# One reordering of two instruction queues in a decoder kernel, in the first block of each batch

## The edit

In steps with n == 0 in which an FFN is under way (23 of the 99 steps), TensorE turns the FFN's input after the heads and not before them; ScalarE makes the FFN's reciprocal deviations before it copies the turned queries to SBUF and not after; and it makes the queries' reciprocal norms after the two squares of the keys and not before them. Nothing is added or removed.

```diff
--- before.py
+++ after.py
@@ -706,12 +706,12 @@
                     pe.wait_ge(w1_loaded, 16 * (f // 4 + 1))
                     pe.wait_ge(ffn_input, f + 1)
                     hid(0, bank_f)
-                if f is not None and n == 0:
-                    turn_tokens(f)
                 if d:
                     pe.wait_ge(heads_copied, g - 2)
                     turn(bank_y, heads, 0, 4).then_inc(heads_turned, 1)
                     turn(bank_y, heads, 4, 8).then_inc(heads_turned, 1)
+                if f is not None and n == 0:
+                    turn_tokens(f)
                 if f is not None and n == 1:
                     pe.wait_ge(hidden_gated, 3 * f + 1)
                     hid(1, bank_f)
@@ -1012,6 +1012,8 @@
                         A(k_t[:, 4 * half:4 * half + 4, 32 + 128 * par:160 + 128 * par], bank_y[:, half, :].rearrange('p (c t) -> p c t', t=128), ACT.Copy).then_inc(k_turned_copied, 1)
                 if f is not None and n == 1:
                     gelu(f, 2, bank_f)
+                if f is not None and n == 0:
+                    inverse(f)
                 if b:
                     act.wait_ge(q_turned, g)
                     A(q_t[:, :, :], turned(bank_z), ACT.Copy).then_inc(q_turned_copied, 1)
@@ -1019,17 +1021,19 @@
 
                         act.wait_ge(k_turned_copied, 2 * g)
                         A(k_t[:, :, 0:32], k_t[:, :, 256:288], ACT.Copy).then_inc(keys_carried, 1)
-                if f is not None and n == 0:
-                    inverse(f)
                 if f is not None and n == 1:
                     nc.scalar.preload_act_table_set(LNEXP)
+                late = f is not None and n == 0
+                if a and not late:
+                    invert_norms(g, 0)
                 if a:
-                    invert_norms(g, 0)
                     for half in range(2):
                         act.wait_ge(k_projected, 2 * g + 1 + half)
                         if due(g):
                             act.wait_ge(k_sums, g)
                         A(squares[:, 1, 512 * half:512 * half + 512], bank_y[:, half, :], ACT.Square).then_inc(k_squared, 1)
+                if a and late:
+                    invert_norms(g, 0)
                 if c:
                     act.wait_ge(probs_turned, g - 1)
                     if due(g - 2):
```

## The program it belongs to

```python
def attn_layer(x, Wqkv, qs, ksc, Wo):
    q, k, v = heads(x @ Wqkv)                  # 16 heads of 64
    q = l2norm(q) * qs
    k = l2norm(k) * ksc
    q = q * cos * scale + rotate_half(q) * sin * scale
    k = k * cos / scale + rotate_half(k) * sin / scale
    out = local_attention(q, k, v)             # windows of 32, own and previous
    return out @ Wo

def ffn_layer(x, g, bln, W1, b1, W2, b2):
    mu = x.mean(-1, keepdims=True)
    var = ((x - mu) ** 2).mean(-1, keepdims=True)
    xn = (x - mu) / jnp.sqrt(var + 1e-05) * g + bln
    a, gate = jnp.split(xn @ W1 + b1, 2, -1)
    return a * jax.nn.gelu(gate, approximate=False) @ W2 + b2

for i in range(6):
    x = attn_layer(shift_tokens(x), ...) + x
    x = ffn_layer(shift_tokens(x), ...) + x
```

## Where the time went without the edit

| what | value |
|---|---|
| median of 3 runs | 2067.36 us (2065.05 to 2070.86) |
| the profiled execution, its own time | 2071.8 us |
| span of its profile | 2070.0 us |
| TensorE busy (matmuls) | 1947.8 us, 94% |
| VectorE busy | 1449.9 us, 70% |
| ScalarE busy | 1371.7 us, 66% |
| GpSimd busy | 1087.3 us, 53% |
| chain that ended last | TensorE 73%, ScalarE 10%, VectorE 10%, issue 6% |
| granted TensorE clock, mean | 0.988 |

### Profiler output for the unedited kernel

The page is one execution under the profiler, slowest core; times in us unless marked ns, Lnnn a source line. Parts: engine busy times, 40 slices in busy tenths (PEclk is TensorE's granted clock), DMA queues, the critical chain, the costliest instruction groups (busy, mean ns, idle before and its releaser), DMA issues.

```text
span 2070.0 us, 75204 instructions
## 1 busy us (share of the span) xinstructions
PE 1947.8 (94%) x32520; PEld 1179.6 (57%) x32520; DVE 1449.9 (70%) x2239; ACT 1371.7 (66%) x2197; POOL 1087.3 (53%) x709
## 2 busy tenths in 40 slices
PE   8989897689999999999999999999999999999987
PEld 5655655355555555555555555565555555555553
DVE  1454545677787778777877777777777787778773
ACT  5565564466777667766776677767766777677763
POOL 1000000497666666666666666666666666666650
PEclk9999998799999999999999999999999999999998
DMA  3000001032223222232222323222332223222220
GB/s 118 2 1 1 2 21 31 22 83 64 63 64 94 74 74 63 64 94 74 73 64 65 82 75 81 74 65 75 85 80 73 65 62 95 74 74 63 64 64 21
DMA packets 82214, 128.39 MB, mean 62 GB/s; under 512 B 17247, under 2 KB 28125, under 8 KB 81885
## 3 DMA queue, kind: packets, MB, share of 16 engines
q1 hardware_dynamic: 81884, 123.59, 23.1%
HBM read 21.81 MB, written 1.05 MB: 11 GB/s over the span
## 4 chain that ended last, share of the span: by engine, by line
PE 73%; ACT 10%; DVE 10%; issue 6%; DMA 0%; ACTq 0%; SPq 0%; DVEq 0%
PE ps L619 13%; PE ps L623 13%; PE ps L645 9%; PE ps L704 7%; PE ps L696 6%; PE ps L689 6%; PE ps L429 4%; PE ps L669 3%; PE ps L628 3%; PE ps L632 2%; DVE work L1287 2%; DVE work L1106 2%; PE ps L525 2%; PE ps L443 1%; ACT work L1000 1%
## 5 line engine op out<-in xcount | busy, mean ns | idle before, releaser
L1457 POOL TENSOR_TENSOR work<-work,RS 128x1024 f32<-128x1024 f32 x192 | 365.6, 1904 | 385.8 <-ACT RS L971 384.7
L1101 DVE TENSOR_TENSOR work<-ps,work 128x512 f32<-128x512 f32 (+1 forms) x288 | 247.9, 861 | 265.7 <-ACT work L1032 228.6
L623 PEld LDWEIGHTS ps<-ident,work 128*128 128x128 f32 x3072 | 344.1, 141 | 118.6 <-issue 90.0
L623 PE MATMUL ps<-ident,work 128*128 128x128 f32 x3072 | 392.8, 275 | 14.6 <-ACT work L1000 11.2
L1476 POOL TENSOR_TENSOR work<-work 128x1024 f32<-128x1024 f32 x96 | 226.0, 2354 | 108.8 <-DVE work L1106 108.8
L1042 ACT ACTIVATE work<-work 128x1024 f32<-128x1024 f32 x96 | 101.6, 1058 | 268.3 <-DVE work L1216 268.3
L1468 POOL TENSOR_TENSOR work<-work 128x1024 f32<-128x1024 f32 x96 | 227.3, 2368 | 52.6 <-DVE work L1106 52.6
L1106 DVE TENSOR_TENSOR work<-ps,work 128x512 f32<-128x512 f32 (+1 forms) x288 | 247.4, 859 | 0.0
L1170 DVE TENSOR_REDUCE SS<-work 128x16 f32<-128x1024 f32 x192 | 231.6, 1206 | 0.0
L696 PEld LDWEIGHTS ps<-work 64*32 64x32 f32 x12288 | 135.0, 105 | 146.0 <-issue 133.3
L619 PE MATMUL ps<-WQ,XS 128*128 128x512 f32 x384 | 189.3, 616 | 8.0 <-issue 4.3
(11 more groups left out here) (185 smaller groups left out, 3094.0 us busy)
## 6 DMA issues: line engine op xcount, KB each, us to landing
work<-work SPq DMA_DIRECT2D x576, 128.0 KB
work<-work SPq DMA_DIRECT2D x336, 64.0 KB
WQ<-in_wqkv SPq DMA_DIRECT2D x6, 512.0 KB, 3.6
WK<-in_wqkv SPq DMA_DIRECT2D x6, 512.0 KB, 4.1
WV<-in_wqkv SPq DMA_DIRECT2D x6, 512.0 KB, 4.2
WO<-in_wo SPq DMA_DIRECT2D x6, 512.0 KB, 3.9
work<-ZR SPq DMA_DIRECT2D x48, 64.0 KB
W<-in_w SPq DMA_DIRECT2D x6, 341.0 KB, 3.5
```

What stands on the lines that cost most here:

```text
L623: m = nc.tensor.transpose(flat(R)[:, t * 128:t * 128 + 128], src[:, t * 128:t * 128 + 128], ident[:, :])
L1101: V.tensor_tensor(h16(cos_part[:, j, cols]), h16(src), rotary_tabs[:, at:at + 64].unsqueeze(1).broadcast_to([PARTS, heads_in, 64]), ALU.mu ...
L1457: U.tensor_tensor(h16(qk_norm[:, j, :]), h16(cos_part[:, j, :]), inv_norms[:, j, :].unsqueeze(2).broadcast_to([PARTS, 16, 64]), ALU.mult). ...
```

## Expected

With n == 0 the engines hand the work round, and VectorE's wait for the FFN's deviations was taken to delay each of 23 steps. Removing it gains 23 x 0.48 = 11 us: 2056.5 us, range 2050 to 2065 us.

## Measured

The kernel needs nearly the same time, 0.19% less.

| | before | after |
|---|---|---|
| median of 22 runs each | 2069.82 us (2065.05 to 2073.44) | 2065.41 us (2061.92 to 2070.92) |
| ratio | | 0.9981, 95% interval 0.9973 to 0.9988 |
| span of the profiled execution | 2070.0 us | 2065.4 us |

The change makes the kernel 4.4 us faster, where about 11 were forecast, and the time lies just outside the range. The profiled span is 4.6 us shorter, but that agreement is partly chance: 2.9 us of it lie ahead of the first score maximum (406.5 us before, 403.6 us after), and 1.7 us are lost again from there to the maximum of step 7, both in work that the change does not touch.

The account below looks back on a forecast made before the run.

Parts of the forecast that it names:

- VectorE waited for the FFN's deviations before its normalisation: Before the FFN's normalisation, VectorE idles 0.62 us for the reciprocal deviations, 13.9 us in 23 steps; the change removes it.
- The keys' squares started early enough: In n == 0 steps the keys' squares start near 1056.7 and the first is done near 1057.2, before normalising ends near 1057.5.
- The later norms of the queries: The queries' norms come about 1 us later, at no cost, since GpSimd has 1.54 us idle before its next sum.
- The forecast sum: Over the 23 changed steps, 23 x 0.48 = 11 us gained, out of 13.9 us at most from the wait itself.
- the next step follows from the earlier maxima and weighing without a fixed point: After each changed step: maxima and weighing come about 0.5 us earlier, and nothing fixed in time holds the next step back.
- The other side: Queries' copy behind the deviations releases scores up to 0.3 us later in 23 steps: 2074 us; slower by over 0.3%: 0.06.

## Review

### Why the prediction was wrong

**The main cause.** The new order gains about 11 us, and some 6 to 7 us of it are given back because TensorE stands still more while its next block of 256 instructions has not arrived. Fillers (TensorE products that nobody reads) show it, as they shift where the blocks end. With fillers that let all blocks end at harmless places and stand away from the changed steps, the change took the kernel from 2088.5 to 2077.9 us, 10.6 us; without fillers it gained 4.4 us, and its trace has 7.2 us more of such stops (21.7 instead of 14.5 us), 6.0 of them in the steps with n == 0, which were changed. With fillers right ahead of the changed steps the gain was 26.4 us with harmless ends (the fillers had made the removed wait longer there). With 66 filler instructions fewer ahead of the first step, which put the end of a block into the second half of the scores of every changed step, it was 0.1 us (2120.4 and 2120.3 us), and that stop had grown from 0.62 to 1.19 us per step.

**What held.** VectorE waited for the FFN's deviations before its normalisation, 13.9 us in 23 places (3.6 of them in the last), and now waits 1.0 us. The keys' squares started early enough behind the queries' copy. The later norms of the queries cost nothing, as GpSimd had room: its idle time before the keys' sum fell from 1.54 to 0.16 us in the step looked at. The forecast sum took 0.48 us for each of the 23 steps. That was a mean of two kinds: 0.71 us where the number f of the FFN is even, 0.30 us where it is odd, as VectorE arrives later there (it adds the attention's output in four pieces and not in two) and had waited only 0.22 us and not 0.62. With blocks ending harmlessly the mean over the 23 steps was 16.23 - 15.75 = 0.49 us (to rounding), so the size was right as a mean, though not for either kind.

**The step that failed** is the sentence that the next step follows from the earlier maxima and weighing without a fixed point, so that the gains of all 23 steps add up. There is such a point: the arrival of TensorE's instructions. The sentence rested on the semaphores alone; TensorE's idle time under "issue", 13.3 us in front of the score matmuls, stood on the page before and was not asked about. A stretch of about 270 instructions, half of the scores, the turn of the weights and the other half, runs through in 2.7 us without a wait, and a block that ends in it is reached soon after the scores begin. In the step with g = 20 the packet that carries the next block started 4.6 us before TensorE reached the block's end in the kernel before, and no stop followed; in the kernel after it started 0.8 us before, and TensorE went on only 2.8 us after its start, a stop of 1.67 us. The step grew by 0.99 us where its like shrank by 0.30. In the pair of kernels whose gain was 0.1 us the packet began 5.6 us after the step's first transfer of values into the windows, with and without the change (medians), while TensorE reached the block's end 7.12 us after that transfer in the kernel before and 6.69 us after it in the changed one: the work came sooner and the instructions did not.

**The other side** that the prediction named, that the queries' copy behind the deviations holds up the scores, did not come about: the steps without a stop show no such loss, and with the stops out of the way the full sum is there.

**What stays open.** What makes the fetch of a block start is not settled: its packet began when TensorE was anywhere from about 20 to 300 instructions short of the block. The late packets go with the transfers into the windows, but no run moved these transfers, so that they hold the packets back is likely and not shown. Where a block ended in the second half of the scores of every changed step, 0.62 us of stop lengthened the step by 0.38 us before the change and 1.19 us by 1.45 us after it, each against the same kernel with harmless ends; why isn't taken apart.

### What to carry to other kernels

In a long unrolled program, look for idle time under "issue" in the middle of a dense run of small matmuls before counting what a removed wait is worth: a wait ahead of such a run may be the time in which the next instructions arrive, and their arrival does not move forward with the work. Measure a change of half a per cent with the instruction stream at more than one alignment, since 66 instructions more or less ahead of the first step moved these kernels by 32 and 58 us, though step 7 came at the same time within 0.3 us. And where filler instructions are used for that, put them away from the wait under study: right ahead of it they raised it from 13.9 to 35.8 us and made the change look worth 26 us.

### What the runs showed of the hardware

- TensorE's instructions arrive in packets of 16.4 KB, and the engine stands still when it needs the next before it is there: 13 stops over 0.5 us in the kernel before, 20 in the kernel after, 37 and 41 with ends of blocks in dense places, 0 and 1 with ends in harmless ones (steps 8 to 95). At all of them TensorE went on 1.2 to 1.6 us after the end of the packet, which itself took 0.9 to 1.8 us.
- The packets of the stops began late among data transfers: within the score matmuls of the two kernels 4.6 to 7.3 us after the first of the step's ten transfers into the windows, which few packets of the other block ends did (3 in each kernel).
- Without such stops most steps repeat to 0.01 us, and the means of the three kinds of steps that the change leaves alone are the same within 0.01 us before and after it (with harmless ends and the fillers away from the changed steps).
- 42 TensorE instructions of filler at the end of the steps with n == 2, 21 pairs of weight load and matmul, made the step behind them 1.09 us longer (18.50 instead of 17.41 us): 19 of the products took 1.22 us, where 64 pairs of the score matmuls run through in 0.86 us.
